# Order of work in the last four blocks of a fused attention and feed-forward kernel

### Which function is being tuned?

```
x = layernorm(x + attention(x))          # linear attention, RMS norm of q, k and of the output
x_prev = x shifted by one token
xr = mu_r * x + (1 - mu_r) * x_prev
xk = mu_k * x + (1 - mu_k) * x_prev
r = sigmoid(xr @ W_r.T)
k_act = square(relu(xk @ W_k.T))
x = layernorm(x + r * (k_act @ W_v.T))
```

### What was edited?

`key_mix_ahead(b)` is true for blocks 6 and 7. For these the key half of the mix moves from the second slot of the block before to its first slot: ACT's `before_part` 0 to 3 stand behind the key activation, DVE's `mixed` 0 to 3 at the slot's end, and POOL's copy of the last token stands ahead of `z_residual`. ACT's rounding of the receptance half (`mixed_high` 2 and 3) moves from the block's own first slot to the end of the slot before. In the first slots of blocks 5 to 7 the activation of the first key half stands ahead of the `z` write. In slot 24 the last output squares stand ahead of the `y` write. No instruction is added or removed.

```
+        def key_mix_ahead(b):
+            return b < BLOCKS and attn_tile(MIX_START + 2 * (b - 1)) is None
...
# ScalarE, first slot
-                    mixed_high(b, 2)
-                    mixed_high(b, 3)
-                    z_write(BT * b - 2)
-                    key_act(b, 0)
-                    key_act(b, 1)
-                    if m is not None:
-                        y_write(m)
-                    if n is not None:
+                    if not key_mix_ahead(b):
+                        mixed_high(b, 2)
+                        mixed_high(b, 3)
+                    if n is None:
+                        key_act(b, 0)
+                        z_write(BT * b - 2)
+                        key_act(b, 1)
+                        if key_mix_ahead(b + 1):
+                            for i in range(KC):
+                                before_part(b + 1, i)
+                    else:
+                        z_write(BT * b - 2)
+                        key_act(b, 0)
+                        key_act(b, 1)
+                        if attn_tile(s + 1) is not None:
+                            y_write(m)
                         o_squares(n)
+                        if attn_tile(s + 1) is None:
+                            y_write(m)
                     z_write(BT * b - 1)
                     gate_of(BT * b)
# ScalarE, second slot
-                    if b + 1 < BLOCKS:
+                    if b + 1 < BLOCKS and not key_mix_ahead(b + 1):
                         for i in range(KC):
                             before_part(b + 1, i)
...
                     gate_of(BT * b + 1)
+                    if key_mix_ahead(b + 1):
+                        mixed_high(b + 1, 2)
+                        mixed_high(b + 1, 3)
# VectorE, first slot
                     z_stats(BT * b - 1)
                     key_low(b, 1)
+                    if key_mix_ahead(b + 1):
+                        for i in range(KC):
+                            mixed(b + 1, i)
# VectorE, second slot: the two pairs of mixed(b + 1, 0 to 3) only where not key_mix_ahead(b + 1)
# GpSimd, first slot
                     mixed_low(b, 1)
+                    if key_mix_ahead(b + 1):
+                        token_before(b + 1)
                     z_residual(BT * b - 1)
# GpSimd, second slot: token_before(b + 1) only where not key_mix_ahead(b + 1)
```

### Where does the old version spend its time?

The page is one execution under the profiler, slowest core; times in us unless marked ns, Lnnn a source line. Parts: engine busy times, 40 slices in busy tenths (PEclk is TensorE's granted clock), DMA queues, the critical chain, the costliest instruction groups (busy, mean ns, idle before and its releaser), DMA issues.

```text
span 371.5 us, 6449 instructions; the slowest of 8 cores (367.6 to 371.5 us)
## 1 busy us (share of the span) xinstructions
PE 353.5 (95%) x2164; PEld 285.0 (77%) x2164; DVE 268.8 (72%) x454; ACT 226.8 (61%) x461; POOL 191.6 (52%) x293
## 2 busy tenths in 40 slices
PE   8999999999999999999999998998998998899993
PEld 4688788878767888888678895876976987797973
DVE  2357755655689889887799987897897849583844
ACT  4455666556765666655878485475565777576651
POOL 1025545544406676557763386384574695626253
PEclk9988999999999999999999999999999999999998
DMA  7994210011102121136405142241431424241011
GB/s 191 314 282 150 57 29 30 31 28 58 56 1 58 56 59 49 37 85 185 131 1 113 44 106 77 59 107 63 80 93 56 86 87 99 72 105 41 28 56 56
DMA packets 54947, 30.84 MB, mean 83 GB/s; under 512 B 35585, under 2 KB 44417, under 8 KB 54914
## 3 DMA queue, kind: packets, MB, share of 16 engines
q1 hardware_dynamic: 54914, 30.43, 30.4%
HBM read 22.03 MB, written 8.39 MB: 82 GB/s over the span
## 4 chain that ended last, share of the span: by engine, by line
PE 50%; DVE 20%; POOL 12%; issue 10%; ACT 7%; DVEq 0%; ACTq 0%; POOLq 0%
PE psum_k L396 5%; PE psum_k L398 5%; PE psum_k L399 5%; DVE area L1059 4%; PE psum_v L396 4%; PE psum_q L396 4%; PE psum_q L399 4%; PE psum_q L398 4%; PE psum_v L398 3%; PE psum_v L399 3%; POOL inv_std L1295 3%; DVE q_prod L991 2%; DVE stats L1027 2%; PE psum_o L396 2%; PE psum_o L399 2%
## 5 line engine op out<-in xcount | busy, mean ns | idle before, releaser
L1235 POOL TENSOR_TENSOR area<-area 128x256 f32<-128x256 f32 x32 | 24.1, 774 | 53.0 <-DVE area L961 53.0
L1292 POOL TENSOR_SCALAR var_eps<-mean_var 128x1 f32<-128x1 f32 x32 | 10.7, 336 | 62.4 <-DVE mean_var L1029 59.9
L396 PE MATMUL psum_q<-wa_hi,key_hi 128*128 128x256 f32 x128 | 36.6, 286 | 1.0 <-DVE wa_lo L1066 1.0
L396 PE MATMUL psum_v<-wa_hi,area_r 128*128 128x512 f32 (+1 forms) x92 | 37.1, 403 | 0.0
L398 PE MATMUL psum_q<-wa_lo,key_hi 128*128 128x256 f32 x128 | 36.2, 283 | 0.0
L399 PE MATMUL psum_q<-wa_hi,key_lo 128*128 128x256 f32 x128 | 36.2, 283 | 0.0
L398 PE MATMUL psum_v<-wa_lo,area_r 128*128 128x512 f32 (+1 forms) x92 | 35.6, 387 | 0.0
L399 PE MATMUL psum_v<-wa_hi,area_r 128*128 128x512 f32 (+1 forms) x92 | 35.6, 387 | 0.0
L1059 DVE SCALAR_TENSOR_TENSOR area<-area,mu 128x256 f32<-128x256 f32 x64 | 30.6, 535 | 4.4 <-ACT area L753 4.4
L1235 POOL TENSOR_TENSOR q_ring<-area 128x256 f32<-128x256 f32 x32 | 24.2, 778 | 17.1 <-DVE area L961 17.1
L785 ACT ACTIVATE y<-h_sum,shift,inv_std 128x512 f32<-128x512 f32 x16 | 13.2, 823 | 32.2 <-POOL shift L1300 32.2
(11 more groups left out here) (176 smaller groups left out, 1086.3 us busy)
## 6 DMA issues: line engine op xcount, KB each, us to landing
area<-x_T SPq DMA_DIRECT2D x16, 256.0 KB, 2.9
x_res<-x SPq DMA_DIRECT2D x16, 256.0 KB, 2.8
y_mid<-y_blocks SPq DMA_DIRECT2D x64, 64.0 KB
area<-y_mid SPq DMA_DIRECT2D x64, 64.0 KB, 2.7
out<-area SPq DMA_DIRECT2D x15, 256.0 KB, 2.1
y<-w_kqv SPq DMA_DIRECT2D x8, 256.0 KB, 6.4
y<-w_ffn SPq DMA_DIRECT2D x6, 256.0 KB, 9.7
q_ring<-w_kqv SPq DMA_DIRECT2D x4, 256.0 KB, 8.1
```

Of the source, the lines that this page charges most:

```text
L396: nc.tensor.matmul(psum, lhs_hi(c), rhs_hi(c), start=(c == 0 and not onto), stop=False, skip_group_check=onto)
L1235: last = nc.gpsimd.tensor_tensor(parts[0][:, :, side], parts[1][:, :, side], parts[2][:, :, 1 - side], ALU.add)
```

### What were the times without the change?

| | |
|---|---|
| time, median of 3 | 371.11 us (370.31 to 371.12) |
| profiled execution, its own time | 373.27 us |
| span of the slowest core | 371.5 us (cores 367.6 to 371.5) |
| PE busy | 353.5 us, 95% |
| DVE, ACT, POOL busy | 72%, 61%, 52% |
| granted TensorE clock, by core | 0.977 to 0.991 |
| last output squares on ACT (L632) | start at 304.84 us, just behind the `y` write of 304.12 |
| POOL's idle time ahead of the work that needs those squares (L1278) | 0.19 us |

### What was predicted before the run?

PE, nearly full in the last blocks, was the bound, so only its gaps could be won: 0.79 + 0.76 + 0.2 + 0.2 and up to 0.1 us a gap, 2.0 us in all, giving 369.1 us, range 368.1 to 370.5.

### What happened to the run time?

Faster: a run takes 0.57% less time than it did.

The kernel takes 369.20 us with the change against 371.11 us before (medians of 7 executions each; ratio 0.9943, 95% interval 0.9925 to 0.9961): 1.9 us faster. One execution of 392.9 us fell in a disturbed state of the chip and is left out of the ratio.

What follows compares the result with a forecast made beforehand.

Steps and rivals of the forecast that it cites:

- the gaps close, with little to spare: Ahead of the receptance products of blocks 6 and 7: inputs come 1.1 to 1.5 us earlier, against a 0.8 us gap.
- the two waits: PE's idle times for POOL's low part ahead of the receptance products of blocks 6 and 7: 0.79 and 0.76 us won.
- the slower first matmul behind a gap: On PE, the first matmul after idle time runs slower; closing gaps was to win up to 0.1 us each.
- taking DVE's key mixes out of its second slot: With ACT's moved parts, was to bring receptance mixes, statistics and POOL's low part 1.1 to 1.5 us earlier.
- DVE and POOL holding each other up: Key activation and receptance low parts slow each other 0.5 us in three blocks, gaps stay: 372.3 us; chance of slower 0.04.
- this rival: The low parts on DVE and POOL slowing each other, gaps staying: 372.3 us; chance of slower by over 0.3%, 0.04.
- the two small gains: About 0.2 us ahead of block 7's first value product; no more than 0.2 us from the earlier last output squares.

### Why was the prediction right, and where terms were off?

The kernel went from 371.11 to 369.20 us, ratio 0.9943 (0.9925 to 0.9961); 369.1 us had been forecast.

- **The cause.** The gain comes from making the key half of the mix of blocks 6 and 7 one slot ahead. It takes ACT's four multiplications of the token before, 1.70 us, from the head of the second slot and puts them one slot ahead, where ACT had idle time, 2.62 us of it in one piece. The receptance mix, the layer norm statistics behind it in DVE's queue and the low part behind those in POOL's queue all come sooner, POOL's low part of block 6 by 1.16 us (1.1 to 1.5 had been forecast), so PE no longer idles 0.79 and 0.76 us for POOL ahead of two receptance products. With this part alone the kernel took 369.42 us (ratio 0.9949); with everything but this part it took 370.97 us (ratio 0.999). From the start of block 4's key product to the last matmul PE needed 74.65 us before, 72.85 us with this part alone, 74.49 us with only the rest, and 72.67 us with both.

- **Right: the gaps close, with little to spare.** In the trace after, POOL's second low part of block 6 ends at 331.79 + 3.01 = 334.80 us. PE starts the first matmul that needs it at 334.85 us, at once behind the one before it, which started at 334.62 us. Even so PE lost about 0.1 us there: the next matmul started 0.33 us later instead of 0.23, and with POOL's low parts another 0.5 us sooner the stage from receptance to value product took 5.47 us instead of 5.59.

- **A term that was mis-sized: the two waits.** The sum took the idle times as they stand in the profile, 0.79 and 0.76 us. The stages from key to receptance product became 0.95 and 0.92 us shorter, 0.16 us more for each. These stages end where the receptance product starts, so this is not the slower first matmul behind a gap, for which the sum had up to 0.1 us. The profile counts idle time from the end of the matmul before, which takes 0.28 us, while without a wait the next one starts 0.12 us behind its start; the difference is the 0.16 us. The slower first matmul itself was sized about right: the one behind it started 0.31 us later in the kernel before (336.46 to 336.77) and 0.24 us later in the kernel after (333.46 to 333.70).

- **A step that failed: taking DVE's key mixes out of its second slot was counted as a help.** The prediction named it beside the move of ACT's parts as what brings the receptance mixes forward. With only DVE's mixes put back, ACT's parts still ahead, the kernel took 368.54 us and PE's stretch was 72.35 us, 0.3 us shorter than with the whole change. DVE's mixes had only followed ACT's parts, so they cost nothing in their old place; moved ahead, they run while POOL takes the scale and shift of a tile, its `shift` takes 0.71 us instead of 0.26, and ACT's `z` write and all behind it come 0.5 us later. Without that, POOL's low parts come 1.69 us sooner than before the change instead of 1.16: the whole of the 1.70 us that ACT's parts cost.

- **A term that was missing from the sum: DVE and POOL holding each other up, which was named only as the way to a slower kernel.** The key activation ahead of the `z` write puts DVE's low part of it beside POOL's low parts of the receptance mix. POOL's pair then takes 2.97 us instead of 2.50, and in block 5, where PE was already waiting for it, PE lost 0.29 us inside the receptance product. With the old order in block 5 alone POOL's pair took 2.51 us and the pause was gone, but PE then lost 0.23 us more inside the receptance product of block 6, and its whole stretch stayed at 72.7 us. In the forecast this was to cost 0.5 us in each of three blocks and leave the gaps open; in blocks 6 and 7 PE lost only about 0.1 us each (5.59 and 2.86 us from receptance to value product, where 5.47 and 2.75 were reached without it), and most of it probably fell into time that the key mix had just freed. The time given for this rival, 372.3 us, is not quite its own sum either: 371.11 + 3 * 0.5 less the two small gains of 0.2 is 372.2 us.

- **The two small gains: one above its bound, one right.** The last output squares ahead of the `y` write shortened the wait ahead of block 5's key product from 1.01 to 0.74 us; with the swap undone it was 1.01 us again. That is 0.27 us where at most 0.2 had been forecast. The squares came 3.6 us sooner and not 2.5, but that counted for nothing, since POOL was occupied till shortly before; its work on them began 0.24 us sooner. The key activation ahead of the `z` write gave 0.18 us ahead of block 7's first value product, where 0.2 had been forecast; from receptance to value product it was 2.86 us with the swap and 3.05 us with the swap undone. It needs the key mix too: with both swaps and no key mix ahead the wait was gone from that place, but PE paused inside the receptance product instead, and the stage took 3.10 us. On balance this swap is worth nothing: 72.85 us with the key mix alone, less the 0.27 us of the squares, is 72.58 us, and PE needed 72.67 with both swaps.

- **The sum.** The total was close in part because two faults cancelled: the two waits gave 0.32 us more than the sum had for them, and the receptance products of blocks 5 and 6 took 0.29 and 0.03 us longer, for which the sum had nothing.

### What carries over to other kernels?

When an in-order engine holds up a chain, look for what stands ahead of it in the queue and where the same engine idles a little earlier: moving 1.7 us of ACT work in each of two blocks into idle time of the slot before was worth 1.8 us in all, nearly what PE had lost to the two waits, while reordering what only waited for it (DVE's half) was worth nothing and cost 0.3 us. Before work is moved into an idle stretch of DVE, see what POOL does then, and the other way round; and don't expect a delay that is removed in one stage to reach the end if the next stage waits for another engine that didn't become earlier.

### What did the runs show of the hardware?

In these traces DVE and POOL hold each other up on elementwise operations that read two tiles of SBUF, the memory on the chip that the engines share. The view of POOL's low parts by duration, kernel after, block 6 (shortest, median and longest in ns):

```profile
L1353 POOL TENSOR_TENSOR wa_lo<-area,wa_hi x2: 1297/1521/1745, 331.8 to 333.0; 128x512 fp32r<-128x512 f32 x2
```

Of two equal operations one took 1.30 us and the one that DVE's low part preceded took 1.75 us; DVE's took 1.48 us in block 5, where the same line took 0.67 us at 320.25 us, with POOL idle or on an operation of 128x1. The Trainium skill's page "SBUF — State Buffer", section "Who interferes with whom", says that a DVE instruction with two SBUF inputs contends with a GpSimd instruction that reads SBUF, that the ports the two engines share are an exclusive lock, and that issue order decides who blocks. The trace agrees: DVE's low part issued at 315.36, behind POOL's first (315.04), and ended at 316.84, and POOL's second, which follows it, is the one that became longer.

Small operations on POOL pay too: a shift of 128x1 took 0.71 us beside DVE's mixes and 0.26 us without them. And the stretch of 74.65 us repeated within about 0.1 us on eight cores, so 0.3 us could be read from a single execution, where whole executions of the changed kernel ranged from 368.34 to 369.37 us.
